# A decoder layer on one core, with its steps on PE, ACT, POOL and DVE put in a new order

## The chip, the cores and the metric

One core of one Trainium2 chip runs the program. The metric is device time in microseconds (us), the median of the runs shown; lower is better. The kernel before took 1555.38 us (3 runs, 1555.21 to 1556.72).

## What is computed

Sixteen sequences of 256 tokens with 128 channels go through one decoder layer. Cut to what matters:

```
x = layernorm(x + ssm(x));  x = layernorm(x + cross(x, ctx));  x = layernorm(x + moe(x))

def ssm(x):                       # 256 inner channels, 16 states
    hs, gate = split(x @ in_w.T);  u = silu(conv4(hs) + conv_b)
    dt, Bm, Cm = split(u @ xp_w.T);  each rmsnorm'ed;  dt = softplus(dt @ dt_w.T + dt_b)
    h[t] = exp(dt[t] * A) * h[t-1] + dt[t] * u[t] * Bm[t]       # for each of 16 states n
    y = sum_n h[..., n] * Cm[..., n] + u * D
    return (y * silu(gate)) @ out_w.T

def cross(x, ctx):                # 8 heads; 16*64 context rows as keys, of 96 channels
    sim = q @ k.T * scale;  sim = (sim - mean(sim)) * 1.5 + mean(sim)
    return softmax(sim) @ v @ Wout + bout

def moe(x):                       # 8 experts of width 128, the best 2 of each token
    p = sigmoid(x @ router_w.T);  top_w = top2(p) / sum
    return sum over the two of top_w * (relu(x @ w1_e) ** 2 @ w2_e)
```

## The kernel before

A block is 128 channels by 256 tokens of the scan, and the same 256 tokens for the other two parts; there are 16 blocks. Each engine has its own program, written out by hand, and they meet through semaphores alone; an engine runs its list strictly in order. `run_pipeline` (line 75) calls an engine's `iteration(i)` for i = -3 to 17: six passes are written out, ten (i = 3 to 12) are a loop with a jump back, five are written out again. A pass has eight steps, h = 0 to 7, one for each head of the cross-attention. While block i is in its attention, block i+1 is in its scan, block i+2 in the products, convolution and gates ahead of its scan, block i-1 in its experts, block i-2 in its last layernorm and store. The passes i = 0 to 15 are the heavy ones.

What a step of the attention does, for one head g and for later heads:

- PE `queries` (lines 485 to 487) makes the folded query of head g+3 in the bank `gaps`; ACT copies it as `q_hi` (765), DVE takes the rest as `q_lo` (1049).
- PE `row_gaps` (433) and `row_sums` (443) multiply that query with differences and sums of key pairs into the banks `gaps` and `sums`, once for each half of the tokens (0 and 1). ACT `half_gap` (705) takes |gaps| (it releases the bank), and DVE `row_max` (971) the row's largest score out of `sums` and |gaps|. Each half uses the same bank, so the order is gaps 0, half_gap 0, gaps 1, half_gap 1. PE `rows` (493) turns the two columns of maxima of head g+2 into a row.
- PE `scores` (410 to 412) makes four tiles of 128 keys by 512 in the banks st0 and st1, each of three matmuls; ACT `exp_scores` (666) takes their exponentials; PE `weigh` (420) multiplies each with the context. Tiles 2 and 3 of a head are weighed in the next step. PE `weigh_values` (513) makes the head's output `z`, and DVE divides and adds it to `acc` (1101, 1108).

In the same steps run the other blocks' parts. Tables (`SCANS`, line 33, `DECAYS`, line 35; not changed) say which of the 16 states are scanned in a step: 4 in h0; 5, 6 in h1; 7, 8, 9 in h2; 10, 11, 12 in h3; 13 in h4; 14, 15 in h5; 0 of the next block in h6; 1, 2, 3 in h7. A state takes an exponential on ACT (`decay`, 675), a product dt*u*B on POOL (`drive`, 847), and on DVE a scan (949), a product with C (957) and a sum into `ysum` (963). Decays and drives go through rings of four buffers, so that of state n waits for the scan of state n-4.

- h6: DVE `y` (1042) = ysum * gate; PE multiplies it with out_w (569); DVE adds the token (`res1`, 1054) and takes moments; layernorm `x1` (985). h7: PE transposes x1 (550), ACT and DVE split it into x1_hi and x1_lo (1038).
- h0: the convolution on DVE (996, 1000); h1: `sg` (1113); h2: POOL makes the channels `u` (894), PE multiplies them with xp_w (601); h3: dt_w (618); h4, h5: the chain of softplus, which ends on POOL with step_w (872), dt (877) and dtu = dt*u (880), of which all drives of the block are made; h6: `start_sum` (900); h7: the gate (858).
- h4, h5: layernorm `x2`, its transposes (583), the route through the experts (DVE 1067 to 1096). h5, h6, h7 and h0 each take two experts: PE `expert_hidden` (459 to 461, six matmuls), ACT `hidden_relu` (689) and a square (696), PE `expert_outs` (474), DVE sums (1146). h1 and h2: the last moments and layernorm.

Of the kernel before, what the change touches and what calls it, by code (L numbers as in the profile page):

```python
# [14 lines left out]
N = 16  # L15
# [76 lines left out]
def decoder(nc, d, out):  # L92
    with ExitStack() as ctx:
# [283 lines left out]
        def _(pe):  # L377
# [144 lines left out]
            def iteration(i):  # L522
                jn, jf, js, jx = i + 3, i + 2, i + 1, i - 1
                for h in range(HEADS):
# [10 lines left out]
                    if valid_head(g + LEAD) and h < HEADS - 1:  # L535
                        queries(i, g, h, nh)
# [35 lines left out]
                    if valid_head(g + LEAD) and h == HEADS - 1:  # L572
                        row_gaps(g + LEAD, nh, 0)
                        row_sums(g + LEAD, nh, 0)
                    if valid_head(g + LEAD) and h < HEADS - 1:
                        row_gaps(g + LEAD, nh, 0)
                        row_sums(g + LEAD, nh, 0)
                    if valid(jx) and h == 4:
# [6 lines left out]
                    if valid_head(g):  # L585
                        scores(g, hd, 2)
                    if valid_head(g - 2):
                        weigh_values(i, g, h, hd, pairs)
                    if valid_head(g + LEAD) and h < HEADS - 1:
                        row_gaps(g + LEAD, nh, 1)  # L590
                        row_sums(g + LEAD, nh, 1)
# [11 lines left out]
                    if valid_head(g + LEAD) and h == HEADS - 1:  # L603
                        row_gaps(g + LEAD, nh, 1)
                        row_sums(g + LEAD, nh, 1)
                    if valid_head(g):
                        scores(g, hd, 3)
# [5 lines left out]
                    if valid(jf) and h == 3:  # L613
                        pe.wait_ge(xn_ready, jf + 1)
                        pe.wait_ge(mb_drained, front_base(jf) + 4)
                        values_read(g - 1)
                        for ct in range(CT):
                            m = mm(mb[:, L * ct:L * ct + L], dt_w[:, 128 * ct:128 * ct + 128], xn[0:R, :], start=True, stop=True)
                        m.then_inc(mb_full, 1)
                    if experts:  # L620
                        if last(je) and p < PAIRS - 1:
                            expert_hidden(je, p + 1)
                        expert_outs(je, p)
                    if valid_head(g):
                        weigh(g, hd, 1, pairs)
                    if valid(jn) and h == 7:
# [6 lines left out]
                        m.then_inc(mb_full, 1)  # L633

# [3 lines left out]
        def _(act):  # L638
# [68 lines left out]
            def iteration(i):  # L707
                jn, jf, js, jx, jo = i + 3, i + 2, i + 1, i - 1, i - 2
                for h in range(HEADS):
# [13 lines left out]
                    decay_part(0)  # L723
                    if valid(jf) and h == 6:
# [8 lines left out]
                    if valid(jf) and h == 3:  # L733
                        act.wait_ge(mb_full, front_base(jf) + 4)
                        fn(rms[:, :], mb[0:G3, 0:L], ACT.Ln, bias=EPS_RMS).then_inc(mb_drained, 1)
                        act.wait_ge(mb_drained, front_base(jf) + 4)
                        fn(rms[:, :], rms[:, :], ACT.Exp, scale=-0.5).then_inc(rms_ready, 1)
                    if valid_head(g):
                        exp_scores(g, hd, 0)
# [6 lines left out]
                    if valid(js) and h == 7:  # L746
                        act.wait_ge(mb_full, back_base(js) + 2)
                        fn(x1_hi[:, :], mb[:, 0:L], ACT.Copy).then_inc(x1_hi_ready, 1)
                    if valid(jf) and h == 7:
                        act.wait_ge(gs_log_ready, jf + 1)  # L750
                        fn(gs[:, :, :], gs[:, :, :], ACT.Exp).then_inc(gs_ready, 1)
                    if valid(jf) and h == 2:
                        act.wait_ge(sg_log_ready, jf + 1)
                        fn(sg[:, :, :], sg[:, :, :], ACT.Exp).then_inc(sg_ready, 1)  # L754
                    if valid(jf) and h == 0:
                        if due(past := jf):
                            act.wait_ge(gate_ready, past)
                        act.wait_ge(mb_full, front_base(jf) + 2)
                        fn(vz[:, CT:2 * CT, :], mb[:, :].rearrange("p (c t) -> p c t", c=CT), ACT.Copy).then_inc(mb_drained, 1)
                    if valid_head(g + 2):  # L760
# [450 lines left out]
```

## Time and profile before

| | us |
|---|---|
| median of 3 runs | 1555.38 (1555.21 to 1556.72) |
| profiled execution, its own time | 1555.65 |
| its span | 1553.8 |
| PE busy | 1350.5 (87%) |
| DVE busy | 1291.0 (83%) |
| ACT busy | 1004.4 (65%) |
| POOL busy | 497.5 (32%) |
| mean granted clock of TensorE | 0.939 |

The span is the profiled execution from its first to its last instruction; 1.85 us of that execution's time lie around it. Busy shares are means over a short beginning, sixteen heavy passes, which are alike but for the loop's jump, and an end with attention and experts alone. A pass is read as the stretch from one first gaps matmul of h7 to the next.

### The profile page before, as it was taken

Reading aid. Unit: us, or ns where it says so; the run is one execution under the profiler, and the core shown is the slowest. Engines: PE = TensorE matmul, PEld = TensorE weight load, DVE = VectorE, ACT = ScalarE, POOL = GpSimd, SP = SyncE. Lnnn points to the kernel's source line nnn. Section 1 sums busy time; section 2 is a strip of 40 time slices with the busy share of each in tenths; the row PEclk is TensorE's granted clock in tenths of the full one; section 3 lists DMA queues with packets and bytes.
Section 4 is the critical chain, followed back from the end, with each engine's and each line's share of the span. In section 5 each row is a group of like instructions: output and inputs, shape, how many; then the busy total and the mean of one; then the engine's idle time right before and its main releaser. Section 6 shows DMA issues by size and latency. Waiting matters only on the chain. (4 is left out here: it accounts for less than half of the span.)

```text
span 1553.8 us, 23126 instructions
## 1 busy us (share of the span) xinstructions
PE 1350.5 (87%) x5696; PEld 891.7 (57%) x5696; DVE 1291.0 (83%) x3118; ACT 1004.4 (65%) x2202; POOL 497.5 (32%) x389
## 2 busy tenths in 40 slices
PE   4128999999989989898998989899898999999996
PEld 2014556666565656566565656656565665656664
DVE  4988898989978988897998888899888999987333
ACT  4436767677757767675766767577676767665552
POOL 2653423333232422324242232424232242420000
PEclk9557999999999999999999999999999999999997
DMA  7032111030202103020210202121030212100000
GB/s 236 5 115 76 42 64 49 4 117 4 100 21 82 38 4 113 4 86 34 82 38 17 100 4 82 38 82 34 5 115 4 82 34 83 35 4 1 4 1 7
DMA packets 33920, 79.45 MB, mean 51 GB/s; under 512 B 4864, under 2 KB 16448, under 8 KB 33824
## 3 DMA queue, kind: packets, MB, share of 16 engines
q1 hardware_dynamic: 33376, 78.29, 14.9%
q14 instruction: 75, 0.61, 0.1%
q8 instruction: 21, 0.34, 0.1%
q10 hardware_dynamic: 448, 0.20, 0.1%
HBM read 75.86 MB, written 2.62 MB: 51 GB/s over the span
## 5 line engine op out<-in xcount | busy, mean ns | idle before, releaser
L420 PE MATMUL gb<-p_t,ctx 128*97 128x512 f32 x1024 | 516.4, 606 | 0.0
L847 POOL TENSOR_TENSOR db<-dtu,b_all 128x512 f32<-128x512 f32 x256 | 344.2, 1361 | 177.6 <-DVE state L949 174.8
L949 DVE TENSOR_TENSOR_SCAN state<-da,db 128x512 f32<-128x512 f32 x256 | 349.3, 1364 | 37.2 <-issue 18.5
L666 ACT ACTIVATE p_t<-st 128x512 f32<-128x512 f32 x512 | 300.8, 590 | 88.4 <-PE st L412 88.1
L705 ACT ACTIVATE w<-gaps 128x512 f32<-128x512 f32 x256 | 152.5, 596 | 232.4 <-PE gaps L433 228.3
L410 PE MATMUL st<-q_hi,key_hi 97*128 97x512 f32 x512 | 267.6, 523 | 1.6 <-ACT p_t L666 0.6
L675 ACT ACTIVATE da<-dt,a_neg 128x256 f32<-128x256 f32 (+1 forms) x512 | 229.0, 500 | 5.6 <-DVE state L949 4.4
L433 PE MATMUL gaps<-key_gap,q_hi 96*128 96x512 f32 x256 | 134.3, 525 | 84.9 <-DVE q_lo L1049 83.0
L411 PE MATMUL st<-q_lo,key_hi 97*128 97x512 f32 x512 | 206.9, 404 | 0.0
L420 PEld LDWEIGHTS gb<-p_t,ctx 128*97 128x97 f32 x1024 | 155.3, 168 | 88.2 <-issue 71.3
L412 PE MATMUL st<-q_hi,key_lo 97*128 97x512 f32 x512 | 205.7, 402 | 0.0
L971 DVE CUSTOM_DVE_ANT_0 larger<-sums,w 128x512 f32<-128x512 f32 x256 | 175.8, 687 | 30.1 <-issue 15.6
L957 DVE TENSOR_TENSOR state<-state,c_all 128x512 f32<-128x512 f32 x256 | 177.0, 691 | 12.7
L963 DVE TENSOR_TENSOR ysum<-ysum,state 128x512 f32<-128x512 f32 x256 | 174.9, 683 | 4.6
L433 PEld LDWEIGHTS gaps<-key_gap,q_hi 96*128 96x128 f32 x256 | 51.9, 203 | 147.3 <-issue 105.5
L410 PEld LDWEIGHTS st<-q_hi,key_hi 97*128 97x128 f32 x512 | 99.5, 194 | 51.2 <-issue 34.9
L411 PEld LDWEIGHTS st<-q_lo,key_hi 97*128 97x128 f32 x512 | 100.7, 197 | 42.2 <-issue 30.8
L443 PE MATMUL sums<-key_sum,q_hi 96*128 96x512 f32 x256 | 116.7, 456 | 6.5 <-DVE mx L971 5.9
L412 PEld LDWEIGHTS st<-q_hi,key_lo 97*128 97x128 f32 x512 | 99.0, 193 | 23.8
L894 POOL TENSOR_TENSOR u<-vz,sg 128x512 f32<-128x512 f32 x16 | 20.4, 1276 | 274.7 <-ACT sg L754 274.7
L1049 DVE TENSOR_TENSOR q_lo<-gaps,q_hi 96x256 fp32r<-96x256 f32 x128 | 52.9, 413 | 51.8 <-ACT q_hi L765 50.7
L513 PEld LDWEIGHTS mb<-wvo,g_t 97*128 97x128 f32 x512 | 82.8, 204 | 15.1 <-ACT g_t L768 1.5
(146 smaller groups left out, 2043.7 us busy)
## 6 DMA issues: line engine op xcount, KB each, us to landing
b_all<-bc_rows SPq DMA_DIRECT2D x64, 512.0 KB, 4.3
c_all<-bc_rows SPq DMA_DIRECT2D x64, 512.0 KB, 6.1
x_t<-in_x_t SPq DMA_DIRECT2D x16, 128.0 KB, 2.1
x_tok<-in_x SPq DMA_DIRECT2D x16, 128.0 KB, 2.1
out<-out_tok SPq DMA_DIRECT2D x16, 128.0 KB, 4.4
w<-in_w SPq DMA_DIRECT2D x2, 512.0 KB, 6.8
p_t<-in_wq_t SPq DMA_DIRECT2D x1, 512.0 KB, 6.0
p_t<-in_wo SPq DMA_DIRECT2D x1, 512.0 KB, 7.3
```

The lines of the kernel that those rows point to most:

```text
L410: mm(st[c % 2][:, :], key_hi[:, ks], hi, start=True, stop=False)
L411: mm(st[c % 2][:, :], key_hi[:, ks], lo, start=False, stop=False)
L412: mm(st[c % 2][:, :], key_lo[:, ks], hi, start=False, stop=True).then_inc(st_full, 1)
L420: m = mm(gb[0:CD + 1, :], ctx_1[:, kt, :], p_t[:, kt, :, :].rearrange("p a q -> p (a q)"), start=kt == 0, stop=kt == KT - 1)
L433: mm(gaps[:, :], q_hi[0:CD, h, 128 * qt:128 * qt + 128], key_gap[:, :], start=True, stop=True).then_inc(gaps_full, 1)
L666: fn(p_t[:, CH * (h % 2) + c, :, :], st[c % 2][:, :].rearrange("p (a q) -> p a q", a=2), ACT.Exp).then_inc(p_ready, 1)
L675: m = fn(da[:, n % RING, ct, t], dt[:, ct, t], ACT.Exp, scale=a_neg[:, ct, n:n + 1])
L847: tt(db[:, n % RING], dtu[:, :, :], b_all[:, n:n + 1, :].to_broadcast([128, CT, L]), ALU.mult).then_inc(db_ready, 1)
L949: v.tensor_tensor_scan(state[:, :], da[:, n % RING].rearrange("p c t -> p (c t)"), db[:, n % RING].rearrange("p c t -> p (c t)"), 0.0, ALU ...
L957: v.tensor_tensor(states, states, c_all[:, n:n + 1, :].to_broadcast([128, CT, L]), ALU.mult).then_inc(hc_ready, 1)
L963: v.tensor_tensor(ysum[:, :, :], ysum[:, :, :], state[:, :].rearrange("p (c t) -> p c t", c=CT), ALU.add).then_inc(ysum_done, 1)
L971: v.tensor_tensor_reduce(larger[:, KEYS // 2 * qt:KEYS // 2 * (qt + 1)], sums[:, :], spread[:, qt, :], 0.5, LOWEST, ALU.add, ALU.max, mx[: ...
```

## The change

The same instructions are issued, but for a few waits and registers, in a new order on all four engines; the tables of states stay. POOL's drives, which stood one state ahead of DVE's scans, now stand by DECAYS, with three places in a step. The line numbers of the changed kernel are higher by 7 on POOL and by more on DVE. Cut to its core:

```diff
 # PE
-                    if valid_head(g + LEAD) and h < HEADS - 1:
-                        queries(i, g, h, nh)
                     if valid_head(g):
                         scores(g, hd, 0)
...
+                    if valid_head(g - 1):
+                        weigh(g - 1, (hd - 1) % HEADS, 2, pairs)
+                    if valid_head(g + 2):
+                        rows(g + 2)
+                    if valid_head(g + LEAD) and h == HEADS - 1:
+                        queries(i, g, h, nh)
+                    if valid_head(g + LEAD) and h < HEADS - 1:
+                        queries(i, g, h, nh)
+                    if valid_head(g - 1):
+                        weigh(g - 1, (hd - 1) % HEADS, 3, pairs)
                     if valid_head(g):
                         scores(g, hd, 1)
-                    if valid_head(g + 2):
-                        rows(g + 2)
-                    if valid_head(g - 1):
-                        weigh(g - 1, (hd - 1) % HEADS, 2, pairs)
-                        weigh(g - 1, (hd - 1) % HEADS, 3, pairs)
                     if valid_head(g + LEAD) and h == HEADS - 1:
-                        queries(i, g, h, nh)
-                    if experts and (p == 0 or not last(je)):
-                        expert_hidden(je, p)
+                        row_gaps(g + LEAD, nh, 0)
+                    if valid_head(g + LEAD) and h < HEADS - 1:
+                        row_gaps(g + LEAD, nh, 0)
                     if valid(js) and h == 6:
                         pe.wait_ge(y_ready, js + 1)
...
+                    if valid_head(g - 2) and h % 2 == 1:
+                        weigh_values(i, g, h, hd, pairs)
...
-                    if valid_head(g):
-                        scores(g, hd, 2)
-                    if valid_head(g - 2):
+                    if experts and (p == 0 or not last(je)):
+                        expert_hidden(je, p)
+                    if valid_head(g - 2) and h % 2 == 0:
                         weigh_values(i, g, h, hd, pairs)
                     if valid_head(g + LEAD) and h < HEADS - 1:
                         row_gaps(g + LEAD, nh, 1)
...
+                    if valid_head(g):
+                        scores(g, hd, 2)
...
+                    if valid_head(g):
+                        scores(g, hd, 3)
+                    if valid_head(g + LEAD) and h < HEADS - 1:
                         row_sums(g + LEAD, nh, 1)
                     if valid_head(g):
                         weigh(g, hd, 0, pairs)
+                    if experts:
+                        if last(je) and p < PAIRS - 1:
+                            expert_hidden(je, p + 1)
+                        expert_outs(je, p)
 # ACT: the second part of the decays, from behind the squares to ahead of g_t and half_gap 0
+                    decay_part(1)
...
                     if valid_head(g + LEAD) and h < HEADS - 1:
                         half_gap(g + LEAD, 0)
...
                     if experts:
                         square(je, p)
-                    decay_part(1)
 # POOL
-                    if 0 in states:
-                        drive(jd, 0)
-                    for k, n in enumerate(states):
-                        if n + 1 < N:
-                            drive(jd, n + 1)
-                        if n == 0:
-                            start_sum(jd)
-                        if k == 0 and valid(jf) and h == 2:
-                            channels(jf)
...
+                    drive_part(0)
+                    drive_part(1)
+                    if valid(jd) and h == 6:
+                        start_sum(jd)
+                    drive_part(2)
...
+                    if valid(jf) and h == 2:
+                        channels(jf)
 # DVE
+                    if valid(jo) and h == 1:
+                        dve.wait_ge(acc2_added, E * (jo + 1))
+                        moments(2, jo, acc2)
...
-                    if valid(js) and h == 6:
-                        dve.wait_ge(ysum_done, N * (js + 1))
-                        dve.wait_ge(gate_ready, js + 1)
-                        v.tensor_tensor(y[:, :, :], ysum[:, :, :], gate[:, :, :], ALU.mult).then_inc(y_ready, 1)
...
+                    scan_part(0)
                     if valid_head(g + LEAD):
+                        dve.wait_ge(q_hi_ready, g + LEAD + 1)
+                        v.tensor_tensor(q_lo[0:CD, nh, :], gaps[0:CD, 0:L], q_hi[0:CD, nh, :].bitcast(F32), ALU.subtract) \
+                            .then_inc(q_lo_ready, 1)
+                    if valid(js) and h == 6:
+                        dve.wait_ge(ysum_done, N * (js + 1))
+                        dve.wait_ge(gate_ready, js + 1)
+                        v.tensor_tensor(y[:, :, :], ysum[:, :, :], gate[:, :, :], ALU.mult).then_inc(y_ready, 1)
...
+                    add_part(0)
+                    if valid_head(g + LEAD):
+                        row_max(g + LEAD, 0)
+                    scan_part(1)
+                    if valid(jf) and h == 0:
+                        convolve(jf, (0, 1))
                     if valid_head(g - 2):
...
-                    scan_part(1)
...
                     read_part(1)
+                    add_part(1)
...
+                    scan_part(2)
                     if valid_head(g + LEAD):
                         row_max(g + LEAD, 1)
+                    read_part(2)
```

What else moves on DVE: the moments of the last layernorm (h1) go from behind the first product with C to the head of the step; the first part of the route (den_logit to tied, h5) from ahead of row_max 0 to the head of the step; the second half of the convolution (h0) and sg (h1) ahead of the experts' sums.

The order of the instructions on PE, in step h1 of the loop, up to the first gaps matmul: queries (485 to 487), scores (410 to 412), weigh (420), rows (493), gaps 0 (433). Before:

```order
L485 MATMUL gaps<-x1_hi,wqk_hi 96x256
L486 MATMUL gaps<-x1_lo,wqk_hi 96x256
L487 MATMUL gaps<-x1_hi,wqk_lo 96x256
L407 ISA
L410 MATMUL st0<-q_hi,key_hi 128x512
L411 MATMUL st0<-q_lo,key_hi 128x512
L412 MATMUL st0<-q_hi,key_lo 128x512
L410 MATMUL st1<-q_hi,key_hi 128x512
L411 MATMUL st1<-q_lo,key_hi 128x512
L412 MATMUL st1<-q_hi,key_lo 128x512
L493 MATMUL sums<-ident_r,mx 97x128 x2
```

Now, from the first scores of the same step on:

```order
L410 MATMUL st0<-q_hi,key_hi 128x512
L411 MATMUL st0<-q_lo,key_hi 128x512
L412 MATMUL st0<-q_hi,key_lo 128x512
L416 REGISTER_ALU
L420 MATMUL gb<-p_t,ctx_1 97x512
L491 REGISTER_ALU
L493 MATMUL sums<-ident_r,mx 97x128 x2
L485 MATMUL gaps<-x1_hi,wqk_hi 96x256
L486 MATMUL gaps<-x1_lo,wqk_hi 96x256
L487 MATMUL gaps<-x1_hi,wqk_lo 96x256
L416 REGISTER_ALU
L420 MATMUL gb<-p_t,ctx_1 97x512
```

The queries moved behind the first scores, one weigh and the rows; the second weigh and the second scores now stand between them and gaps 0.

POOL in step h2 of the loop (db is a drive, u the channels), with the semaphores that each row waits for. Before:

```order
L846 REGISTER_ALU [waits bc_loaded2,dtu_ready]
L847 TENSOR_TENSOR db<-dtu,b_all 128x512 [waits scan_done]
L891 REGISTER_ALU
L894 TENSOR_TENSOR u<-vz,sg 128x512 [waits skip_ready,sg_ready]
L846 REGISTER_ALU [waits bc_loaded2,dtu_ready]
L847 TENSOR_TENSOR db<-dtu,b_all 128x512 [waits scan_done]
L846 REGISTER_ALU [waits bc_loaded2,dtu_ready]
L847 TENSOR_TENSOR db<-dtu,b_all 128x512 [waits scan_done]
```

Now:

```order
L853 REGISTER_ALU [waits bc_loaded2,dtu_ready]
L854 TENSOR_TENSOR db<-dtu,b_all 128x512 [waits scan_done]
L853 REGISTER_ALU [waits bc_loaded2,dtu_ready]
L854 TENSOR_TENSOR db<-dtu,b_all 128x512 [waits scan_done]
L853 REGISTER_ALU [waits bc_loaded2,dtu_ready]
L854 TENSOR_TENSOR db<-dtu,b_all 128x512 [waits scan_done]
L898 REGISTER_ALU
L901 TENSOR_TENSOR u<-vz,sg 128x512 [waits skip_ready,sg_ready]
```

The channels moved behind all three drives of the step.

DVE around the border of steps h5 and h6 in the loop (acc2: the experts' sums; y, q_lo and res1 as above). Before:

```order
L1146 SCALAR_TENSOR_TENSOR acc2<-fb,top_w,acc2 128x128 x2
L1042 TENSOR_TENSOR y<-ysum,gate 128x512
L1048 REGISTER_ALU
L1049 TENSOR_TENSOR q_lo<-gaps,q_hi 96x256
L1052 ISA
L1054 TENSOR_TENSOR res1<-mb,x_tok 128x256
```

Now:

```order
L1156 SCALAR_TENSOR_TENSOR acc2<-fb,top_w,acc2 128x128 x2
L1065 REGISTER_ALU
L1066 TENSOR_TENSOR q_lo<-gaps,q_hi 96x256
L1071 TENSOR_TENSOR y<-ysum,gate 128x512
L1095 ISA
L1097 TENSOR_TENSOR res1<-mb,x_tok 128x256
```

y and q_lo changed places.

## Rows read from the trace of the kernel before

**Rows 1.** Windows view, one pass: length; busy of PE, PEld, DVE, ACT, POOL; clock; DMA; GB/s.

```profile
714.02:805.01 90.99, 83.37 (x354) 55.06 (x355) 79.39 (x195) 62.01 (x138) 30.57 (x25) 0.96 0.16 51
```

**Rows 2.** Timeline of PE there (start, length, [idle before]): six gaps 0, one expert matmul.

```profile
714.02 0.47 PE L433 MATMUL gaps<-key_gap,q_hi 96*128 96x512 f32 x1 [0.56 <-DVE q_lo L1049]
...
728.69 0.76 PE L433 MATMUL gaps<-key_gap,q_hi 96*128 96x512 f32 x1 [2.95 <-DVE q_lo L1049]
...
740.97 0.47 PE L433 MATMUL gaps<-key_gap,q_hi 96*128 96x512 f32 x1 [0.16 <-DVE q_lo L1049]
...
750.34 0.47 PE L433 MATMUL gaps<-key_gap,q_hi 96*128 96x512 f32 x1
...
762.02 0.47 PE L433 MATMUL gaps<-key_gap,q_hi 96*128 96x512 f32 x1 [1.92 <-DVE q_lo L1049]
...
780.87 0.28 PE L460 MATMUL fb<-x_lo,w_hi 128*128 128x256 f32 x1
...
781.47 0.39 PE L433 MATMUL gaps<-key_gap,q_hi 96*128 96x512 f32 x1
...
805.01 0.47 PE L433 MATMUL gaps<-key_gap,q_hi 96*128 96x512 f32 x1 [0.57 <-DVE q_lo L1049]
```

**Rows 3.** Timeline of DVE in that pass.

```profile
716.63 2.34 DVE L949 TENSOR_TENSOR_SCAN state<-da,db 128x512 f32<-128x512 f32 x1
...
727.00 1.23 DVE L949 TENSOR_TENSOR_SCAN state<-da,db 128x512 f32<-128x512 f32 x1 [2.09 <-issue]
...
752.95 2.16 DVE L949 TENSOR_TENSOR_SCAN state<-da,db 128x512 f32<-128x512 f32 x1
...
780.96 0.16 DVE L1067 TENSOR_SCALAR den_logit<-ex_logit 128x16 f32<-128x16 f32 x1
...
781.85 0.68 DVE L963 TENSOR_TENSOR ysum<-ysum,state 128x512 f32<-128x512 f32 x1
...
790.97 1.64 DVE L1042 TENSOR_TENSOR y<-ysum,gate 128x512 f32<-128x512 f32 x1
...
792.54 0.41 DVE L1049 TENSOR_TENSOR q_lo<-gaps,q_hi 96x256 fp32r<-96x256 f32 x1
```

**Rows 4.** Windows view of two stretches of that pass.

```profile
728.70:733.20 4.50, 4.50 (x12) 3.53 (x13) 2.84 (x9) 2.21 (x5) 0.88 (x1) 0.50 0.00 0
...
760.10:770.00 9.90, 7.98 (x34) 5.45 (x35) 9.51 (x24) 6.16 (x15) 1.28 (x1) 1.00 0.71 223
```

**Rows 5.** Timeline of PE in a pass outside the loop: gaps 0 of h7, h0, h1.

```profile
354.28 0.47 PE L433 MATMUL gaps<-key_gap,q_hi 96*128 96x512 f32 x1 [0.61 <-DVE q_lo L1049]
...
366.91 0.47 PE L433 MATMUL gaps<-key_gap,q_hi 96*128 96x512 f32 x1 [0.86 <-DVE q_lo L1049]
...
376.51 0.47 PE L433 MATMUL gaps<-key_gap,q_hi 96*128 96x512 f32 x1 [0.17 <-DVE q_lo L1049]
```

**Rows 6.** Timeline of PE: gaps 0 of two steps of attention alone; a gaps 1.

```profile
1467.12 0.56 PE L433 MATMUL gaps<-key_gap,q_hi 96*128 96x512 f32 x1
...
1475.34 0.56 PE L433 MATMUL gaps<-key_gap,q_hi 96*128 96x512 f32 x1
...
107.45 0.77 PE L433 MATMUL gaps<-key_gap,q_hi 96*128 96x512 f32 x1 [0.35 <-ACT w L705]
```

**Rows 7.** Timeline of POOL in the pass of rows 1.

```profile
749.01 1.28 POOL L894 TENSOR_TENSOR u<-vz,sg 128x512 f32<-128x512 f32 x1 [19.43 <-ACT sg L754]
...
750.26 3.76 POOL L847 TENSOR_TENSOR db<-dtu,b_all 128x512 f32<-128x512 f32 x3
...
790.79 1.28 POOL L880 TENSOR_TENSOR dtu<-dt,u 128x512 f32<-128x512 f32 x1
...
792.31 2.68 POOL L847 TENSOR_TENSOR db<-dtu,b_all 128x512 f32<-128x512 f32 x2 [0.24 <-POOL dtu L880]
```

**Rows 8.** Source view of y on DVE: shortest, median, longest in ns; first and last start.

```profile
L1042 DVE TENSOR_TENSOR y<-ysum,gate x16: 681/1642/1699, 93.9 to 1418.9; 128x512 f32<-128x512 f32 x16
```

**Rows 9.** The page's costliest groups: the decays on ACT.

```profile
L675 ACT ACTIVATE da<-dt,a_neg 128x256 f32<-128x256 f32 (+1 forms) x512 | 229.0, 500 | 5.6 <-DVE state L949 4.4
```

More of the change, by code:

```diff
@@ L612, in iteration @@
                         m.then_inc(fb_full, 1)
[L613 to L625, printed above, removed]
                     if valid(jn) and h == 7:
@@ L633, in iteration @@
                         m.then_inc(mb_full, 1)
+                    if valid(jf) and h == 3:
+                        pe.wait_ge(xn_ready, jf + 1)
+                        pe.wait_ge(mb_drained, front_base(jf) + 4)
+                        values_read(g - 1)
+                        for ct in range(CT):
+                            m = mm(mb[:, L * ct:L * ct + L], dt_w[:, 128 * ct:128 * ct + 128], xn[0:R, :], start=True, stop=True)
+                        m.then_inc(mb_full, 1)
+                    if valid_head(g):
+                        weigh(g, hd, 1, pairs)
             run_pipeline(pe, iteration, fold)
@@ L745, in iteration @@
                         fn(step_in[:, 1, :], mb[:, L:2 * L], ACT.Identity, bias=dt_b[:, 1:2]).then_inc(mb_drained, 1)
[L746 to L760, printed above, removed]
-                        act.wait_ge(row_full, g + 3)
-                        fn(q_hi[CD:CD + 1, h, :], sums[CD:CD + 1, 0:L], ACT.Copy).then_inc(row_ready, 1)
-                    if valid_head(g + LEAD):
-                        act.wait_ge(q_full, g + LEAD + 1)
-                        fn(q_hi[0:CD, nh, :], gaps[0:CD, 0:L], ACT.Copy).then_inc(q_hi_ready, 1)
                     if valid_head(g - 1) and hd % 2 == 0:
@@ L818, in iteration @@
                         fn(step_l[:, :, :], step_e[:, :, :], ACT.Ln, bias=1.0).then_inc(step_l_ready, 1)
+                    if valid(jx) and h == 4:
+                        act.wait_ge(fb_full, 2 * jx + 2)
+                        if due(past := ROUTE * jx):
+                            act.wait_ge(route, past)
+                        fn(ex_logit[:, :, :], fb[:, 0:QT * E].rearrange("p (q e) -> p q e", q=QT), ACT.Exp, scale=-1.0).then_inc(fb_drained, 1)
+                    if valid(jx) and h == 3:
+                        inverse_std(1, jx)
+                    if valid(jf) and h == 2:
+                        act.wait_ge(mb_full, front_base(jf) + 3)
+                        fn(xd_sq[:, :], mb[0:G3, 0:L], ACT.Square).then_inc(xd_sq_ready, 1)
+                        fn(xd[:, :], mb[0:G3, 0:L], ACT.Copy).then_inc(mb_drained, 1)
                     if valid(jn) and h == 7:
@@ L852, in iteration, with drive_part @@
                     jd = js if h < FIRST else js + 1
-                    states = [n for n in SCANS[h] if n is not None] if valid(jd) else []
+                    def drive_part(k):
+                        if valid(jd) and DECAYS[h][k] is not None:
+                            drive(jd, DECAYS[h][k])
                     if valid(jf) and h == 7:
@@ L872, in iteration @@
                         tt(step_w[:, :, :], step_e[:, :, :], step_w[:, :, :], ALU.subtract).then_inc(step_r_ready, 1)
+                    if valid(jf) and h == 5:
                         pool.wait_ge(step_s_ready, jf + 1)
@@ L1096, in iteration @@
                             v.tensor_scalar(top_w[:, qt, :], top_p[:, qt, :], top_rec[:, qt:qt + 1], None, ALU.mult).then_inc(route, 1)
+                    if valid(js) and h == 6:
+                        dve.wait_ge(mb_full, back_base(js) + 1)
+                        dve.wait_ge(x_tok_loaded, 16 * (js + 1))
+                        v.tensor_tensor(res1[:, :, :], mb[:, 0:QT * H].rearrange("p (q c) -> p q c", q=QT), x_tok[:, :, :], ALU.add) \
+                            .then_inc(mb_drained, 1)
+                        dve.wait_ge(mb_drained, back_base(js) + 1)
+                        moments(0, js, res1)
+                    add_part(0)
+                    if valid_head(g + LEAD):
+                        row_max(g + LEAD, 0)
+                    scan_part(1)
+                    if valid(jf) and h == 0:
+                        convolve(jf, (0, 1))
                     if valid_head(g - 2):
```

162 lines of the change are left out of this document (71 added, 91 removed).

## Prediction, made before the changed kernel was run

> **What bounds the kernel now.** First the windows view of one heavy pass, cut from gaps 0 of h7 to the next gaps 0 of h7 [rows 1]: of 90.99 us PE is busy 83.37 and DVE 79.39, with a mean clock of 0.96. Neither bounds the pass alone. So the second view is PE's timeline at the one place where the two engines meet in every step: gaps 0, which PE can only start when DVE's q_lo is done [rows 2]. The reader is to see that the steps are of two kinds. Before h7, h0 and h3 PE stood 0.56, 2.95 and 1.92 us for q_lo: there DVE's list is the longer one. Before h2 and h5 the row has no idle time: there PE's list is. A microsecond taken from the engine that is not the longer one in a step gives nothing, so each edit is priced by the step in which it lies. The intervals are 14.67 (h7 to h0), 12.28 (h0 to h1), 9.37 (h1 to h2), 11.68 (h2 to h3), 19.45 (h3 to h5) and 23.54 (h5 to h7).
>
> Third, DVE's timeline says what makes its stretches long [rows 3]. Two scans take 2.34 and 2.16 us where the scan in h0 takes 1.23. In the loop DVE stands 2.09 us with nothing to wait for ("issue") at the jump back, just ahead of the first scan of h0. y takes 1.64 us.
>
> Fourth, the clock [rows 4]. In the 4.50 us behind the stand of 2.95 us the granted clock is 0.50, that is 1.2 GHz; behind the stand of 1.92 us it is 1.00, that is 2.4 GHz. In a pass outside the loop there is no jump: PE's stand at h0 is 0.86 us, and h0 to h1 takes 9.60 us instead of 12.28 [rows 5]. So the jump's stand costs a loop pass another 12.28 - 9.60 = 2.68 us through the clock.
>
> There are 15 pass lengths from the first y to the last [rows 8], and 9 jumps back.
>
> **The change part by part**, for one pass.
>
> h5 to h7. The head of the route (den_logit to tied, 781.85 - 780.96 = 0.89 us [rows 3]) goes to the head of the step, out of the stretch in which DVE is the longer engine, -0.9. y now stands behind q_lo. That looks like a gain of y's 1.64 us, but y ends when POOL's dtu lets it start and run: dtu takes 790.79 to 792.07 [rows 7], y 790.97 to 792.61, and what follows y up to h7's gaps 0 (out_w, res1, moments, layernorm, transpose, x1_lo, queries) takes 805.01 - 792.61 = 12.40 us [rows 2, 3] and stays. So nothing for y. The six expert matmuls move from ahead of gaps 0 to behind it; five of them take 781.47 - 780.87 = 0.60 us [rows 2], 0.12 each, and the work is only moved. -0.9.
>
> h7 to h0. DVE is the longer engine and has the same work: the three scans of h7, the first of them 2.34 us beside POOL's drives, and the jump's 2.09 us. scan 1 now stands ahead of the division of z, and rowmax 1 behind scan 2; neither is removed. 0, so the stand and the fall of the clock stay.
>
> h0 to h1. PE is the longer engine, and the expert matmuls now lie in this interval: 6 x 0.12 x 2 = 1.44 us at half clock, less the 0.35 us of a wait of gaps 1 that they fill [rows 6], +1.1 behind each of the 9 jumps; 0.72 - 0.35, +0.4 in the six others. Mean of 15: +0.8.
>
> h1 to h2. PE again. An attention step alone takes 1475.34 - 1467.12 = 8.22 us [rows 6], 1.15 less than 9.37: the rest is waits for q_lo and for the second sums. The last moments (0.8 us of DVE, an estimate from the rows of like size, 0.68 for a 128x512 sum [rows 3]) leave the stretch between q_lo and row_max 0, and the second sums go behind two tiles of scores. What stays is a wait of gaps 1 for |gaps| 0, as only the first sums and weigh_values lie between; where little lay between, PE stood 0.35 us [rows 6]. 8.22 + 0.35 - 9.37 = -0.8.
>
> h2 to h3. DVE is the longer one. POOL's u (749.01 to 750.29) ran just ahead of two drives [rows 7], and the scan at 752.95 ran beside the last of these three, 2.16 us. Now the drives stand first; they wait for scans, so POOL does them one at a time. 2.16 - 1.23 = -0.93.
>
> h3 to h5. The row of maxima waits for a later row_max 1: +0.1.
>
> Sum: -0.9 + 0 + 0.8 - 0.8 - 0.93 + 0.1 = -1.73 us a pass, x 15 = -26. At the end, attention alone has PE as its only bound, and the wait of gaps 1 comes to some six steps x 0.35 = +2. The start: u of the second block now waits behind its drives, 0, with 2 us to either side. The profiled execution's own time is 1555.65, so 1555.65 - 26 + 2 = 1531.7; the median of the runs is 0.27 lower, so **1531.5 us**.
>
> Bounds of this case: with nothing for the expert matmuls in h0 to h1 it is 0.8 x 15 = 12 lower, 1519.5; with nothing from the route's head 0.9 x 15 = 13.5 higher, 1545.
>
> **The rivals.**
>
> *The stand at h0 shrinks below the point where the clock falls (faster).* In h7 scan 1 comes earlier now. If it, or the first scan, no longer runs beside a drive, DVE's stretch shortens by 2.34 - 1.23 = 1.11 us, and PE's stand at h0 goes from 2.95 to 1.84. A stand of 1.92 kept the clock [rows 2, 4], so the 2.68 us would come back too. -1.11 x 15 - 2.68 x 9 = -41: 1490. For it: the row at 762.02. Against: POOL has the same five drives in a string there.
>
> *y slips behind POOL's next product, and the clock falls at h6 (slower).* Before, y started 0.18 us after dtu [rows 3, 7]. Now q_lo stands ahead of it. If q_lo (it waits for ACT's copy of queries that PE makes later than before) starts y after dtu's end, at 792.07, the first drive of h6 (792.31, half of 2.68, so 1.34) takes its place beside y, and y ends some 1.3 later. PE has already done gaps 0 and stands at out_w; its stand grows from some 1.2 (y's 1.64 less the 0.47 of gaps 0) to 2.5 us, and the clock falls for some half of the time it does at h0, 1.34. The point from which it decides is PE's stand at out_w beyond the 1.92 us that kept the clock. +1.28 + 1.34 - 1.73 = +0.9 a pass, x 15 + 2 = +15: 1571. For it: y is held by POOL in at least half of the blocks (0.681 shortest, 1.642 median [rows 8]), and PE gets queries to ACT later. Against: DVE may reach q_lo a whole y earlier.
>
> *The collision in h2 only moves.* u has to run somewhere; behind the third drive it may meet the first scan of h3. Then the 0.93 comes back: -0.80 x 15 + 2 = -10: 1545.5. The trace shows a scan beside u's string at 2.16 against 1.23. The Trainium skill ("SBUF — State Buffer", "Who interferes with whom") says that a DVE instruction with two SBUF inputs and a GpSimd one that reads SBUF exclude each other for the whole instruction, by which of them starts first; by that rule an order can only choose the victim. Rows 3 agree with it (2.34 for 1.23), and nothing in the sum above is taken from it.
>
> *ACT is late for |gaps|.* Two decays now stand ahead of half_gap 0 in h1, h2, h3 and h7: 229.0 / 512 = 0.45 us each [rows 9], 0.9 for a state. Less the 0.47 us in which gaps 0 itself is made [rows 2], that is 0.43 a step that gaps 1 and row_max 0 wait longer, x 4 = 1.7 a pass, and the gain is gone: -1.73 + 1.7 = 0, x 15 + 2: 1557. ACT is busy 62.01 of 90.99, so it need not be on the path.
>
> **How the numbers follow.** Forecast 0.43; clock regained 0.12; y slips 0.20; collision moves 0.15; ACT late 0.10. The range from 1500 to 1572 leaves out most of the faster rival (0.12) and as little beyond the slower one (0.08). The forecast's own range is 1519.5 to 1545. 0.2% is 3.1 us, about what a measurement of this kernel can tell from no change. Faster: 0.43 + 0.12 + most of 0.15 = 0.68. Same: 0.10, ACT late. Slower: 0.20 and a remainder of 0.02.
>
> **What would show it.** In the changed kernel's PE timeline one pass of the loop should be 89.5 us long. h1 to h2 should be near 8.6 and h2 to h3 near 10.8, with the first scan of h2 at 1.23 us; h0 to h1 near 13.4; the stand at h0 near 2.9 us and the clock behind it at 0.50. Expert matmuls should stand behind gaps 0 without idle time. The forecast is wrong if out_w at h6 has a stand of 2 us or more with a clock of 0.50 behind it (y slips), if the stand at h0 is below 2 us with a clock of 1.00 (clock regained), if the first scan of h3 takes over 2 us (collision moved), or if gaps 1 shows idle time by |gaps| of 0.8 us or more in h1, h2 and h7 (ACT late).

## The result and the profile after the change

The changed kernel takes 1485.92 us (median of 4 runs, 1483.98 to 1487.35), the kernel before 1555.71 in the same comparison: a ratio of 0.955, interval 0.9533 to 0.9566. It is 70 us faster where 24 were forecast, and it lies below the range. The profiled execution has a span of 1485.6 us.

The page's busy times after, then the windows view of one loop pass from gaps 0 of h7 to the next (columns as in [rows 1]), and of 4.50 us behind the jump:

```profile
PE 1344.8 (91%) x5696; PEld 886.7 (60%) x5696; DVE 1248.5 (84%) x3118; ACT 1006.2 (68%) x2202; POOL 532.6 (36%) x389
```

```profile
681.33:767.01 85.68, 82.24 (x355) 54.37 (x354) 76.65 (x195) 61.95 (x137) 33.19 (x25) 0.98 0.17 54
...
695.85:700.35 4.50, 4.50 (x18) 4.03 (x19) 3.97 (x12) 1.86 (x4) 0.90 (x1) 0.62 0.00 0
```

Against [rows 1] a pass is 5.31 us shorter. PE's busy time fell by 1.13 us only; its idle time fell from 7.62 to 3.44. PE's timeline of that pass shows where (gaps 0 of h7, h0, h1, h2, h3, h5, then out_w of h6, and gaps 0 of the next h7):

```profile
681.33 0.40 PE L433 MATMUL gaps<-key_gap,q_hi 96*128 96x512 f32 x1
...
695.85 0.62 PE L433 MATMUL gaps<-key_gap,q_hi 96*128 96x512 f32 x1 [2.73 <-DVE q_lo L1066]
...
707.33 0.47 PE L433 MATMUL gaps<-key_gap,q_hi 96*128 96x512 f32 x1
...
715.81 0.39 PE L433 MATMUL gaps<-key_gap,q_hi 96*128 96x512 f32 x1
...
726.05 0.47 PE L433 MATMUL gaps<-key_gap,q_hi 96*128 96x512 f32 x1 [0.25 <-DVE q_lo L1066]
...
744.60 0.40 PE L433 MATMUL gaps<-key_gap,q_hi 96*128 96x512 f32 x1
...
755.57 1.13 PE L572 MATMUL mb<-out_w,y 128*128 128x128 f32 x8 [0.24 <-DVE y L1071]
...
767.01 0.40 PE L433 MATMUL gaps<-key_gap,q_hi 96*128 96x512 f32 x1
```

Of the stands in [rows 2] the ones at h7, h1 and h3 are gone but for 0.25 us; the one behind the jump, at h0, is still there with 2.73, and the clock behind it still falls, here to a mean of 0.62. DVE's timeline (the second scan of h7, which can meet POOL's string of drives; the scan behind the jump; the first and the second scan of h2; q_lo and y of h6) and POOL's u:

```profile
683.27 1.82 DVE L956 TENSOR_TENSOR_SCAN state<-da,db 128x512 f32<-128x512 f32 x1
...
694.16 1.23 DVE L956 TENSOR_TENSOR_SCAN state<-da,db 128x512 f32<-128x512 f32 x1 [2.56 <-issue]
...
714.00 1.23 DVE L956 TENSOR_TENSOR_SCAN state<-da,db 128x512 f32<-128x512 f32 x1
...
717.49 1.23 DVE L956 TENSOR_TENSOR_SCAN state<-da,db 128x512 f32<-128x512 f32 x1
...
754.00 0.42 DVE L1066 TENSOR_TENSOR q_lo<-gaps,q_hi 96x256 fp32r<-96x256 f32 x1
754.35 0.97 DVE L1071 TENSOR_TENSOR y<-ysum,gate 128x512 f32<-128x512 f32 x1
```

```profile
714.32 1.99 POOL L901 TENSOR_TENSOR u<-vz,sg 128x512 f32<-128x512 f32 x1 [2.64 <-ACT sg L746]
```

Against [rows 3] the second scan of h2 is back at 1.23 us, that of h7 at 1.82 instead of 2.34. In all 256 scans, 31 took over 2 us before and one does now; the time beyond 1.23 us fell from 34 to 11 us. POOL pays for a part of it: u meets the first scan of h2 and takes 1.99 us instead of 1.28, and POOL's busy time as a whole rose from 497.5 to 532.6 us.

From the starts of gaps 0 come the intervals, summed over the 15 passes (i = 0 to 14), with the prediction's terms times 15. The last two columns are of the two kernels with the loop written out, from the experiments below:

```
            before   after   change   forecast | written out: before   after   change
h0 to h1    163.8    164.8    +1.0      +12    |              136.4    144.7    +8.3
h1 to h2    139.1    127.1   -12.0      -12    |              139.1    127.6   -11.5
h2 to h3    173.7    155.5   -18.2      -14    |              174.5    156.2   -18.3
h3 to h4    153.9    145.7    -8.2  }   +1.5   |              154.4    146.2    -8.2
h4 to h5    142.1    132.3    -9.9  }          |              142.2    133.0    -9.2
h5 to h7    346.1    331.3   -14.8      -13.5  |              342.9    327.5   -15.4
h7 to h0    205.5    200.5    -5.0        0    |              188.3    175.1   -13.2
sum                          -67.0      -26    |                               -67.4
```

The start is 2.2 us shorter, the end 1.1 longer.

### The profile page after: what moved, and what is told of

Its sections match the earlier page's. It is cut to its first block, busy times and chain, and to the rows that moved or that the text cites. A ratio compares the mean times of both kernels' runs of the same rounds, so it can differ in the third digit from the quotient of the medians.

```text
span 1485.6 us, 23136 instructions
## 1 busy us (share of the span) xinstructions
PE 1344.8 (91%) x5696; PEld 886.7 (60%) x5696; DVE 1248.5 (84%) x3118; ACT 1006.2 (68%) x2202; POOL 532.6 (36%) x389
## 4 chain that ended last, share of the span: by engine, by line
PE 51%; DVE 22%; issue 18%; POOL 6%; ACT 2%; DVEq 1%; POOLq 0%; ACTq 0%
PE gb L420 17%; DVE state L956 7%; PE st L410 5%; PE st L411 5%; PE st L412 5%; PE gaps L433 4%; DVE state L964 4%; DVE ysum L970 3%; PE mb L513 3%; PE sums L443 3%; POOL db L854 2%; PE fb L474 2%; DVE acc L1156 1%; PE mb L637 1%; DVE acc L1118 1%
## 5 line engine op out<-in xcount | busy, mean ns | idle before, releaser
L854 POOL TENSOR_TENSOR db<-dtu,b_all 128x512 f32<-128x512 f32 x256 | 359.9, 1419 | 342.5 <-DVE state L956 339.7
L956 DVE TENSOR_TENSOR_SCAN state<-da,db 128x512 f32<-128x512 f32 x256 | 325.7, 1272 | 35.4 <-issue 24.6
L410 PE MATMUL st<-q_hi,key_hi 97*128 97x512 f32 x512 | 303.8, 593 | 0.0
L433 PE MATMUL gaps<-key_gap,q_hi 96*128 96x512 f32 x256 | 120.2, 470 | 40.7 <-DVE q_lo L1066 36.4
L443 PE MATMUL sums<-key_sum,q_hi 96*128 96x512 f32 x256 | 107.9, 421 | 0.0
L493 PEld LDWEIGHTS sums<-ident_r,mx 128*97 128x97 f32 x256 | 39.8, 165 | 79.5 <-issue 49.0
L513 PE MATMUL mb<-wvo,g_t 97*128 97x129 f32 x512 | 84.2, 289 | 2.2 <-ACT g_t L778 1.2
L493 PE MATMUL sums<-ident_r,mx 128*97 128x128 f32 x256 | 81.2, 399 | 4.9 <-DVE mx L978 4.0
```

Source lines behind the costliest of these rows:

```text
L410: mm(st[c % 2][:, :], key_hi[:, ks], hi, start=True, stop=False)
L433: mm(gaps[:, :], q_hi[0:CD, h, 128 * qt:128 * qt + 128], key_gap[:, :], start=True, stop=True).then_inc(gaps_full, 1)
L854: tt(db[:, n % RING], dtu[:, :, :], b_all[:, n:n + 1, :].to_broadcast([128, CT, L]), ALU.mult).then_inc(db_ready, 1)
L956: v.tensor_tensor_scan(state[:, :], da[:, n % RING].rearrange("p c t -> p (c t)"), db[:, n % RING].rearrange("p c t -> p (c t)"), 0.0, ALU ...
```

## The experiments

The runs took three kernels apart: the changed one, engine by engine; the changed one, edit by edit; and both kernels without the jump. Lines of a diff with - are the changed kernel's, with + the experiment's.

**One engine's order of before.** e1 has PE's old list, with the other three as changed; e2 ACT's; e3 POOL's; e4 those of ACT and DVE. Each undoes that engine's part of the diff above, as here POOL's:

```diff
-                    drive_part(0)
-                    drive_part(1)
+                    if 0 in states:
+                        drive(jd, 0)
+                    for k, n in enumerate(states):
...
+                        if k == 0 and valid(jf) and h == 2:
+                            channels(jf)
```

> The changed kernel with PE's order of before; ACT, POOL and DVE as changed. Theory A (the stands of PE at gaps 0 went because DVE's stretches between two q_lo became shorter; PE's order only had to let gaps 0 go ahead of what does not belong to it): most of the 70 us stays gained, 1500 to 1515, and what is lost lies in h5 to h7, where out_w stands ahead of gaps 0 again. Rival B (the gain is PE's own: scores and queries stand so that no wait of PE is left, whatever the others do): 1540 or more, with stands at gaps 0 and at the second sums in most steps.

> The changed kernel with ACT's order of before; PE, POOL and DVE as changed. Theory A: ACT is busy 62 of 86 us and not on the path, 1486 to 1495. Rival B (ACT's exponentials for PE's tiles and its decays for the scans must stand in the new order, or PE waits for |gaps| and DVE for decays): 1505 or more.

> The changed kernel with POOL's order of before; PE, ACT and DVE as changed. By the prediction's term for h2 (a scan of 2.16 instead of 1.23 us beside u's string of drives) 0.93 x 15 = 14 us are lost: 1500, all of it between h2 and h3. Rival: DVE has slack there now, since PE's stand at h3 has gone from 1.92 to 0.25 us, and only what is beyond the slack shows: 1486 to 1492.

> The orders of PE and POOL as changed, those of ACT and DVE as before (DVE's old order can't go with ACT's new one: they wait for each other). Against the run with the old ACT order alone this is the worth of DVE's order. Theory A: DVE's order carries most of the gain, so 1530 to 1560. Rival B (PE's order carries it): 1500 to 1510.

Measured: old PE 1514.35 (0.9749, interval 0.9719 to 0.9779), old ACT 1535.9 (0.9888, 0.985 to 0.9926), old POOL 1500.27 (0.9644, 0.9608 to 0.968), old ACT and DVE 1556.43 (1.0016, 1.0002 to 1.003). ACT's order, which both theory A and the prediction took for a side matter, costs the most when undone, 50 us; and with ACT and DVE as before, the new lists of PE and POOL give nothing at all. The single losses add to more than the gain, so the engines' orders hang together. PE's old list loses its 28 us in h4 to h7, half of it ahead of h5, where theory A did not look: +14.9 and +22.8 us in h4 to h5 and h5 to h6, -8.7 in h6 to h7, in 15 passes. POOL's part is where the prediction put it: h2 to h3 goes from 155.5 to 173.1 us in 15 passes, +17.6, and the other intervals stay but for h0 to h1. DVE's timeline with the old POOL, the second scan of h2:

```profile
724.72 2.38 DVE L956 TENSOR_TENSOR_SCAN state<-da,db 128x512 f32<-128x512 f32 x1
```

With ACT's old order PE waits in h7 at gaps 1, because ACT stands at the relu with |gaps| 0 queued behind it (PE's and ACT's timelines of that run):

```profile
801.21 0.51 PE L433 MATMUL gaps<-key_gap,q_hi 96*128 96x512 f32 x1 [1.18 <-ACT w L712]
```

```profile
800.07 0.60 ACT L696 ACTIVATE relu<-fb 128x512 f32<-128x512 f32 x1 [1.03 <-PE fb L461]
800.56 0.59 ACT L712 ACTIVATE w<-gaps 128x512 f32<-128x512 f32 x1
```

**ACT's order in two edits.** The second decay late again (f6), and the relu early again (f7):

```diff
-                    decay_part(1)
...
                         square(je, p)
+                    decay_part(1)
```

> The changed kernel with ACT's second decay of a step behind the squares of the experts again, the rest of ACT as changed. Theory C (from the run with ACT's old order: in h6 the scan of the next block's first state waits 1.25 us for its decay, and x1 and with it h7's queries come as much later): +1.2 a pass, in h6 to h7, 1500 to 1506. Rival, the prediction's: decays ahead of |gaps| 0 cost up to 1.7 us a pass, so without them it gets faster: 1470 to 1486.

```diff
+                    if experts:
+                        hidden_relu(je, p)
                     if valid_head(g + LEAD):
                         half_gap(g + LEAD, 0 if h == HEADS - 1 else 1)
...
-                    if experts:
-                        hidden_relu(je, p)
```

> The changed kernel with the relu of the experts ahead of the second |gaps| of a step (in h7 the first) again, the rest of ACT as changed. Theory D (PE now makes the expert matmuls behind gaps 0, so that ACT would stand at the relu with |gaps| queued behind it, as in the run with ACT's old order: gaps 1 of h7 waited 1.18 us): +1.2 a pass, in h7 to h0, 1500 to 1506. Rival: the jump's stand at h0 hides that, 1486 to 1490.

Late decay: 1530.45 (0.985, 0.9833 to 0.9867), 44 us lost; the rival, which was the prediction's, is wrong even in its sign (early decays are worth more than they cost). Early relu: 1498.26 (0.9636, 0.961 to 0.9662), 12 us lost, h7 to h0 up by 17 us in 15 passes and part of it given back at h0 to h1. The late decay's place is h6 to h7, +38 us in 15 passes, twice what theory C said. DVE's, ACT's and PE's timelines of one h6 to h7 show the chain:

```profile
784.12 1.23 DVE L956 TENSOR_TENSOR_SCAN state<-da,db 128x512 f32<-128x512 f32 x1 [2.31 <-ACT da L682]
...
786.48 0.59 DVE L992 TENSOR_SCALAR x<-res,mean_var,rstd 128x128 f32<-128x128 f32 x2
```

```profile
783.16 1.71 ACT L682 ACTIVATE da<-dt,a_neg 128x256 f32<-128x256 f32 x4
```

```profile
787.13 0.44 PE L548 MATMUL mb<-ident,x 128*128 128x128 f32 x2 [1.07 <-DVE x L992]
...
789.82 0.53 PE L485 MATMUL gaps<-x_hi,wqk_hi 128*96 128x256 f32 x1 [1.25 <-DVE x_lo L1051]
790.14 0.42 PE L486 MATMUL gaps<-x_lo,wqk_hi 128*96 128x256 f32 x1
```

The scan of h6 waits 2.31 us for the decay, the layernorm of x1 is queued behind it, and PE stands twice for x1. The queries then take 0.42 us instead of the 0.28 that they take at full clock: the clock fell as well.

**The second scan of a step behind the division again** (f3):

```diff
-                    scan_part(1)
...
                         m.then_inc(acc_added, 1)
+                    scan_part(1)
```

> The changed kernel with DVE's second scan of a step behind the division of z (and step_w) again; ACT's decays stay early. Theory C (the early decay of the run before paid because the second scan now stands ahead of the division, and whatever scan waits there holds up row_max 1 and x1; with the scan later, the rest of DVE's order has the same work in the same step): some of the 50 us of ACT's order is lost in h2 to h4 and h6 to h7, 1492 to 1505. Rival: DVE has slack in every step but h7, so nothing shows: 1484 to 1488.

1522.71 (0.9787, 0.9767 to 0.9807): 37 us lost, more than either theory had, and 22 of them in h7 to h0. The work in h7 is the same, but the scan now starts in the middle of POOL's drives. In seven of the 16 blocks it takes some 3.57 us and ends only 1.1 us after all four of them, as here, where the last of the four starts at 791.97; in seven it takes some 2.34, against 1.82 in the changed kernel. Over the run the scans take 19 us longer. DVE's and POOL's timelines:

```profile
790.77 3.57 DVE L956 TENSOR_TENSOR_SCAN state<-da,db 128x512 f32<-128x512 f32 x1
```

```profile
788.23 5.03 POOL L854 TENSOR_TENSOR db<-dtu,b_all 128x512 f32<-128x512 f32 x4
```

**The places of y, of the route's head and of the expert matmuls.** f2 puts y ahead of q_lo and out_w ahead of gaps 0; g3 puts den_logit to tied behind the first product with C; f1 puts the expert matmuls ahead of gaps 0:

```diff
 # f2
+                    if valid(js) and h == 6:
...
+                        v.tensor_tensor(y[:, :, :], ysum[:, :, :], gate[:, :, :], ALU.mult).then_inc(y_ready, 1)
                     scan_part(0)
 # g3
                     read_part(0)
+                    if valid(jx) and h == 5:
...
+                        v.tensor_tensor(tied[:, :, :, :], other, own, ALU.is_equal).then_inc(route, 1)
 # f1
+                    if experts and (p == 0 or not last(je)):
+                        expert_hidden(je, p)
                     if valid_head(g + LEAD) and h == HEADS - 1:
                         row_gaps(g + LEAD, nh, 0)
```

> The changed kernel with h6 as before: on DVE y ahead of q_lo, on PE out_w ahead of gaps 0. Theory A (gaps 0 no longer waits behind y and out_w; the wait for y stands in no one's way there): h5 to h6 up by 1.1 us of out_w and by a stand of 0.7 for y, h6 to h7 down by the 0.9 of out_w: some +0.9 a pass, 1496 to 1502. Rival B, the prediction's term (y ends when dtu lets it, and what follows it up to h7 stays): 1484 to 1488.

> The changed kernel with the head of the route (den_logit to tied, 0.89 us on DVE in h5) behind q_lo and the first product with C again. The prediction's term: 0.9 x 15 = 13.5 us are lost, 1499, in h5 to h7. Rival E (PE's list is the longer one from h4 to h7 now, and DVE has 0.9 us to spare ahead of row_max 0): 1484 to 1489.

> The changed kernel with the six expert matmuls of h5, h6, h7 and h0 ahead of gaps 0 again. Theory A (they are moved over the border of a step, so the interval h4 to h5 gets 0.72 us back and h0 to h1 loses it; in the loop the stand of 2.8 us at h0 hides them): h4 to h5 from 8.8 to 9.5, h0 to h1 from 11.6 to 10.5 or so in the loop and from 9.5 to 8.8 outside; in all -3 to -10 us, 1476 to 1483. Rival B, the prediction's ledger (only h0 to h1 pays for them, +0.8 a pass, and nothing is gained in h4 to h5): 1474 or less, with h4 to h5 unchanged at 8.8.

f2 takes 1485.95 (0.9569, 0.955 to 0.9587): h5 to h6 gets 20.9 us longer in 15 passes and h6 to h7 21.2 shorter. y's place is worth nothing, as the prediction had it, and theory A was wrong. g3 takes 1490.15 (0.9598, 0.9574 to 0.9623), just above what rival E expected; but its h5 to h6 is 14.3 us longer, the prediction's 13.5, and what hides it is h0 to h1, 11.7 us shorter with the same instructions, as the clock fell less behind the jump. f1 takes 1486.51 (0.9563, 0.9535 to 0.959), inside neither expectation; with the jump, the place of the expert matmuls is worth nothing that can be told: h4 to h5 gets its 9.9 us back, to 142.2 as before; h0 to h1 and h7 to h0 lose 14.0, where the stand at h0 hides PE's work and the clock helps, and h6 to h7 gets 4.2 longer.

**Without the jump, and with the stand behind it filled.** f4 writes the changed kernel's ten loop passes out; g2 puts the expert matmuls, weigh_values and third scores of h0 ahead of its gaps 0:

```diff
 # f4
-    with eng.Fori(3, B - 3) as i:
-        iteration(i)
 # g2
+                    if h == 0 and experts and (p == 0 or not last(je)):
+                        expert_hidden(je, p)
+                    if valid_head(g - 2) and h == 0:
+                        weigh_values(i, g, h, hd, pairs)
+                    if valid_head(g) and h == 0:
+                        scores(g, hd, 2)
```

> The changed kernel with its ten loop passes written out, so that there is no jump back. Theory (the jump costs DVE 2.73 us of standing, PE some 2.85 and the clock behind it; the passes outside the loop take 81.3 us instead of 85.8): 10 x 4.5 less, 1438 to 1446. Rival (the longer program makes the engines stand for their instructions elsewhere, so that the jump's cost is spread, not removed): 1465 or more.

> The changed kernel with PE's expert matmuls, weigh_values and third scores of h0 alone ahead of gaps 0 (some 0.72 + 0.36 + 0.70 = 1.8 us), into the stand of 2.85 us behind the jump. Theory (PE's work is all that counts now, so what is moved into a stand is gained; the clock falls less when the stand is 1.0 us): h7 to h0 unchanged or 0.2 longer, h0 to h1 down by 1.8 to 3.3 in the loop: 1455 to 1470. Rival (DVE is the late one there, and row_max 0, |gaps| 0 and the second sums come no earlier, so that PE waits for them instead): 1478 to 1486.

f4 takes **1440.62** us (0.927, 0.9254 to 0.9285), 45 less than the changed kernel, and is the fastest of all. g2 takes 1480.47 (0.9517, 0.9501 to 0.9533): the stand at h0 falls to 1.01 us, but gaps 1 then waits 0.53 for |gaps| 0. In 15 passes h0 to h1 gets 14.8 us shorter, and h7 to h0 8.6 longer, all of it in the passes outside the loop, which have no stand to fill. The rival's range held. f4 against the same stretch of the kernel before with its loop written out (windows views, h0 to h0, of f4 and of u1):

```profile
678.05:759.31 81.26, 80.71 (x355) 53.19 (x355) 76.15 (x195) 61.96 (x137) 33.07 (x25) 1.00 0.18 58
```

```profile
711.03:796.79 85.76, 80.56 (x355) 53.24 (x355) 79.18 (x195) 61.91 (x137) 30.78 (x25) 1.00 0.16 55
```

PE's idle time is 0.55 us in a pass against 5.20. Its busy time is nearly the same, 80.71 against 80.56.

**The prices without the jump.** The interval h0 to h1 has the same instructions in most of these kernels, and PE is busy in it between 149 and 170 us in 15 passes, by the clock that is granted behind the jump; that blurs every total above by some 10 us. So four kernels were run with the loop written out: the kernel before (u1), and the changed one with the edit of f1 (u2), of g3 (u3) and of e3 (u4).

> The kernel before with its ten loop passes written out. If the change's gain lies in the order and not in what the clock does behind the jump, the difference to the changed kernel written out (1440.6) stays near that of the passes outside the loop, 85.7 - 81.3 = 4.4 us x 14.5: 1504 (908.2 us of ten loop passes replaced by ten of 85.7). If a good part of the 70 us was the clock behind the jump and behind the stand at h3: 1490 or less.

> The changed kernel written out, with the expert matmuls ahead of gaps 0 again: the price of their place without the jump's clock. Theory A (a transfer over the border of a step: h4 to h5 +0.72, h0 to h1 -0.6, the rest 0): 1441 to 1444. Rival (what the passes outside the loop of the first such run showed: h6 to h7 also +0.5, as out_w then waits with the expert matmuls ahead of it): 1448 to 1453.

> The changed kernel written out, with the head of the route behind q_lo again. The prediction's term, as the interval h5 to h6 of the run before showed it (+1.0 a pass): 1441 + 14 = 1455. Rival E (DVE has slack there): 1440 to 1443.

> The changed kernel written out, with POOL's order of before. The prediction's term for h2 (0.93 a pass; 11.18 - 10.25 in the passes outside the loop): 1441 + 14 = 1455. Rival (the loss is hidden by slack when no jump is there): 1440 to 1445.

u1 takes 1508.12 (0.9705, 0.9683 to 0.9727), u2 1455.35 (0.9369, 0.9351 to 0.9386), u3 1455.48 (0.937, 0.9352 to 0.9388), u4 1455.81 (0.9369, 0.9351 to 0.9386). Without a jump the change is worth 1508.12 - 1440.62 = 67.5 us: the gain is the order's, and nearly all of it is there without the clock behind the jump. The route's head costs 14.9 and POOL's old order 15.2, both as the prediction's terms. The expert matmuls' place costs 14.7: h4 to h5 is 9.9 longer, h6 to h7 7.1, and h0 to h1 only 3.0 shorter. So it is no mere transfer over a border, theory A fell, and the rival was nearer: behind gaps 0 the matmuls fill PE's waits in h6 and h0 (idle there 7.1 and 6.8 us in 15 passes instead of 1.1 and 3.6).

## Why the prediction was wrong, step by step

The sum came to -26 us where the passes gave -67. Of the 41 between them, 20 lie in h3 to h5, 11 in h0 to h1, 5 in h7 to h0 and 4 in h2 to h3.

- **What bounds the kernel** was right: the rendezvous at gaps 0, PE's idle time as the thing to gain. 58.7 of the 67.0 us in the passes are PE's idle time (105.3 to 46.6 us), the other 8.4 are busy time, which a lower clock had made longer.
- **h5 to h7**, the route's head: -0.9 forecast, -1.0 measured; u3 gives its price as 14.9 us in all. That y's place is worth nothing: f2 shows it. **h1 to h2**: -0.8, and -0.8 came, in part by luck. The sum took an attention step alone as 8.22 us and kept a wait of 0.35 at gaps 1; in the changed kernel that wait is 0.01 at most in the loop's passes, and the same step of attention alone takes 8.5. Which of its edits does it was not settled, since the last moments can't go back alone (ACT's new order would wait for them). **h2 to h3**: -0.93 forecast, -1.2 measured; e3 and u4 show that it is POOL's order. The scan in question is the second of h2, as that of 2.34 us in h7 is the second there, not the first; and [rows 7] has three drives behind u, not two, of which the scan met the third. The collision moved, as a rival said, but not onto the first scan of h3: u itself takes 1.99 us instead of 1.28, and PE waits for u in none of these passes.
- **The expert matmuls were charged and not credited.** The step that failed first is "the work is only moved": the sum had +0.8 for their arrival in h0 to h1, and nothing for their leaving the stretch ahead of gaps 0 in h4 to h5, which is 9.9 us in 15 passes. So it priced the move at +12 us; f1 shows that with the jump it is worth nothing that can be told, and u2 that without the jump it gains 14.7, as the matmuls also fill waits in their new place.
- **The stand at h3 was priced from one pass.** The prediction took from [rows 2, 4] that a stand of 1.92 us keeps the clock. In 4 of 15 passes of the kernel before, a stand of 1.88 to 1.93 us at h3 was followed by an interval of 11.4 us instead of 9.87. These four are 6 of the 8.2 us of h3 to h4; the rest is idle time. Windows views of the kernel before, h3 to h4 behind a stand of 1.91 us and behind the one of 1.92 (columns as in [rows 1]; the clock is 0.85 and 1.00):

```profile
488.87:500.24 11.37, 11.19 (x38) 7.05 (x38) 9.36 (x24) 7.55 (x19) 0.89 (x1) 0.85 0.83 273
762.02:771.89 9.87, 9.69 (x37) 5.78 (x38) 9.33 (x24) 7.55 (x19) 0.89 (x1) 1.00 0.89 296
```

- **h7 to h0 was called neutral**: "neither is removed. 0". Without the jump it is -13.2 us, and PE's idle time there falls by 14.1 (17.2 to 3.1 us). Where the second scan stands decides how long POOL's drives hold it up (2.34 us before, 1.82 now, up to 3.57 in f3). And DVE now comes to q_lo of h7 ahead of PE (in the pass shown gaps 0 of h7 has no stand), a lead that the next interval spends; no run takes these two apart. A sum over steps, each with the engine that is longer there, has no place for such a lead. With the jump, only 5 us of it remain, as the stand at h0 is there anyway.
- **h0 to h1**: +12 forecast, +1.0 measured, +8.3 without the jump. Of the 8.3 the expert matmuls are 3.0 (u2 against the changed kernel written out: they bring 6.2 us of busy time and fill 3.2 of idle time), against 5.6 for the same place by the prediction's 0.72 - 0.35; what the other 5.3 are stays open. The loop with its jump adds 25.7 us of PE's busy time to this interval in the kernel before and 20.1 in the changed one: the clock behind the jump fell less, and why is not shown.
- **The rivals.** ACT's early decays were priced as a cost, 1.7 us a pass. They are what the second scan's new place needs: f6 loses 44 us; and gaps 1, which was to wait for them, has at most 0.01 us of idle time in h1, h2, h3 and h7 of the loop's passes. The "clock regained" rival gave 1490, near the result, but that is luck, as its mechanism did not happen: the stand at h0 is still 2.73 us and the clock falls there. y did not slip: it starts 0.35 us behind q_lo, ahead of POOL's next drive, and PE waits 0.24 us for it.

The Trainium skill ("SBUF — State Buffer", "Who interferes with whom") has a DVE instruction with two SBUF inputs and a GpSimd one that reads SBUF contend for one port pair, which is an exclusive lock, and lets the order of issue decide who blocks. The runs agree where one of each meets: u takes 1.99 us behind the scan at 714.00, the scan at 683.27 takes 1.82. In f3 the order of the starts does not suffice: the scan that starts at 790.77 ends 1.1 us behind the drive that starts at 791.97. The Trainium skill ("Runtime: NRT & Kernel Launch", "Instruction fetch mechanics") lets a taken branch cost a stall when its target has to be fetched first, and says that kernels prefer full unrolling where possible. The runs agree with the advice: DVE's stall at the jump is some 2.7 us, and without the jumps the kernel is 45 us faster; that fetching is what the stall consists of, no run shows.

## What to carry to other kernels

When a step's work is moved over the point where two engines meet, write its credit and its charge side by side; a ledger with one of the two is wrong by the whole amount. A reordering on four engines is one change: PE's, ACT's and POOL's lists, undone one at a time, lose 28, 50 and 14 us, 92 together where the whole change brings 70, because a queue head (here the relu, or the decay) then blocks what stands behind it. And read a stand in every pass, not in one, before deciding whether the clock survives it.

## What the runs showed of the hardware

A stand of PE of 1.9 us was followed by a lower clock in some passes and not in others of the same kernel (4 of 15 at h3; the mean clock of the next interval was 0.85 in one and 1.00 in another). A scan that starts among POOL's back-to-back products can be held until the last of them, 3.57 us instead of 1.23, and a product that starts behind a scan is held too, u 1.99 us instead of 1.28. The jump back costs DVE 2.1 us in the kernel before and 2.7 in the changed one (18.5 and 24.6 us in 9 jumps), and writing out ten passes took away 47 us of the one and 45 of the other.
